# Window attention and 3x3 convolution: fewer, wider TensorE instructions, straight-line code, and the affine step on GpSimd

### What is the reference?

```python
# gn: group normalisation over 32 groups of 4 channels
v = gn(x)
g = clip((v * ac_w + ac_b) * v, 0.0, 6.0)              # affine step, product, clamp
q, k, v = qkv_w @ g                                    # 384 x 128, per pixel
# windows of 8 x 8 pixels (64 tokens), 16 heads of 8 channels
attn = softmax(q k^T * 8 ** -0.5)                      # 64 x 64 per window and head
o = attn @ v
x = x + proj_w @ o + proj_b
x = x + conv3x3(gn(x), W) + bias                       # 128 -> 128 channels, padding 1
```

### What was edited?

- `scores_t`: q_bd gets one more dimension, one copy for each half of the partitions with zeros in the other half. One matmul then contracts over all 128 partitions and writes 256 columns (32 of them for a unit) where two with 50 partitions and 128 columns each stood (64).
- `weigh`: the exponentials of the two parts of a half stay in one buffer, and there are two such buffers. The sums with ones run once for a half over 256 columns instead of once for a part over 128.
- `v_rows`: 128 tokens are the stationary side and all 128 outputs the moving one: 12 matmuls for a unit instead of 48. The eviction of v goes from two copies of 64 x 512 to four of 64 x 256.
- The two products with the reciprocal sum become one VectorE instruction of 512 columns.
- The affine step on the image (`aff`) moves from VectorE to GpSimd.
- Every turn of both stages is written out; the hardware loops are gone, and so are the semaphore increments of `settle`.
- The order of the calls in `one` is new on every engine.

```diff
-        def iterations(eng, b, one, late=None, at=1 - FIRST):
-            ...
-            with eng.Fori(0, (UNITS - 2 * FIRST) // BUFS) as t:
-                for k in range(BUFS):
-                    one(t * BUFS + (FIRST + k), (FIRST + k) % BUFS, live_at(FIRST))
+        def iterations(b, one, late=None, at=0):
+            for i in range(-FIRST, UNITS + LAST):
+                if i == at and late:
+                    late()
+                one(i, i % BUFS, lambda lead: 0 <= i + lead < UNITS)
...
# scores_t
-                                for r in range(HR):
-                                    rows = slice(64 * r, 64 * r + ROWS + 2)
-                                    at = w * 256 + h * P
-                                    mm = t_.matmul(ps[64 * c:64 * c + 64, ST_B + r, at:at + P],
-                                                   k_pl[rows, md, g, tok], q_bd[rows, md, g, :, tok],
-                                                   start=True, stop=True)
+                            mm = t_.matmul(ps[64 * c:64 * c + 64, ST_B + w, a * 256:a * 256 + 256],
+                                           k_pl[:, md, g, tok], q_bd[:, md, :, g, :, tok],
+                                           start=True, stop=True)
...
# weigh: the sums, now only for odd p
+                    if p % 2:
+                        for j in range(HJ):
+                            for k, col in strips:
+                                col += WIN * j
+                                mm = t_.matmul(ps[32 * k:32 * k + 32, PV_B + h, HALF:2 * HALF], adds[:, j, :], sums_of(h, col),
+                                               start=(j == 0), stop=(j == HJ - 1))
...
# v_rows
-                        for w in range(UW):
-                            tok = slice(w * WIN, (w + 1) * WIN)
+                    for a in range(PAIRS):
+                        tok = slice(a * P, a * P + P)
                         l_hi, l_lo = g_hi[:, md, tok], g_lo[:, md, tok]
                         for k, (lhs, rhs) in enumerate(((l_hi, r_hi), (l_lo, r_hi), (l_hi, r_lo))):
-                                for e in range(2):
-                                    mm = t_.matmul(ps[64 * e:64 * e + 64, GA, tok], lhs, rhs[:, :, e, :],
-                                                   start=(k == 0), stop=(k == 2))
+                            mm = t_.matmul(ps[:, GA, tok], lhs, rhs, start=(k == 0), stop=(k == 2))
...
# VectorE, scale
-                        v.tensor_tensor(scaled[h], ps[:, PV_B + h, 0:HALF], guess[h], ALU.mult).then_inc(scaled_out, 1)
-                        v.tensor_tensor(near[h], ps[:, PV_B + h, HALF:2 * HALF], guess[h], ALU.mult).then_inc(near_out, 1)
+                    v.tensor_tensor(quot[h].rearrange("p (s t) -> p s t", s=2), ps[:, PV_B + h, :].rearrange("p (s t) -> p s t", s=2),
+                                    guess[h].unsqueeze(1).broadcast_to([P, 2, HALF]), ALU.mult).then_inc(quot_out, 1)
...
# GpSimd
+                    if live(4):
...
+                        g.tensor_scalar(aff.rearrange("p (r c) -> p r c", r=WS), img[:, bass.ds(row, WS), bass.ds(col, UCOL)],
+                                        cf[:, A_SLOPE:A_SLOPE + 1], cf[:, A_OFF:A_OFF + 1], ALU.mult, ALU.add).then_inc(aff_done, 1)
```

More of the change, by code:

```diff
@@ L28 @@
 PAIRS = UW // 2
+EACH = UW // PAIRS
 PARTS = 3
@@ L36 @@
 FIRST = 4
+LAST = 3
 G_MAX = 6.0
@@ L105, in build @@
         res = part(5632, 512)
-        scaled = [part(6420 + HALF * h, HALF) for h in range(2)]
-        near = [part(6932 + HALF * h, HALF) for h in range(2)]
+        quot = [part(6420 + 2 * HALF * h, 2 * HALF) for h in range(2)]
+        scaled = [quot[h][:, 0:HALF] for h in range(2)]
+        near = [quot[h][:, HALF:2 * HALF] for h in range(2)]
         cx = part(0, HALO * WIDE).rearrange("p (r c) -> p r c", r=HALO)
@@ L113, in build @@
         c_out = [part(6420 + i * 1024, 1024).rearrange("p (r c) -> p r c", r=CROWS) for i in range(2)]
-        kept = [sb(f"kept{e}", [P, CROWS, SIDE]) for e in range(2)]
+        kept = [late_probs[:, e, :].rearrange("p (r c) -> p r c", r=CROWS) for e in range(2)]
         raw_qkv = part(0, 384).rearrange("p (t c) -> p t c", t=3)
@@ L188, in build, with conv_units @@
         block = ctx.enter_context(nc.Block())
[L190 to L194 removed]
+        def iterations(b, one, late=None, at=0):
+            for i in range(-FIRST, UNITS + LAST):
                 if i == at and late:
                     late()
[L197 to L212 removed]
+                one(i, i % BUFS, lambda lead: 0 <= i + lead < UNITS)
+        def conv_units(one):
+            for t in range(CUNITS):
+                one(t, t % 2, t == 0, t == CUNITS - 1)
         def peeled(i, k):
@@ L259, in _, with write, queries_in @@
             for b in range(BATCH):
+                def write(which, d, md, lo, sent):
+                    after(sp, lo, d)
+                    to = stackd[md, which]
+                    sp.dma_start(to[:, 0:2, :], qk[:, 2 * which:2 * which + 2, :]).then_inc(sent, 16)
+                    sp.dma_start(to[:, 2, :], qk[:, 1 + which, :]).then_inc(sent, 16)
+                def queries_in(d, md):
+                    after(sp, q_sent, d)
+                    after(sp, st_done, d - BUFS)
+                    after(sp, q_in, d - 1)
+                    q_rows = stackd[md, 0].rearrange("(r g j d) s t -> r j (d s) g t", r=HR, g=HG, j=HJ)
+                    for r in range(HR):
+                        for j in range(HJ):
+                            at = 64 * r + HROWS * j
+                            sp.dma_start(q_bd[at:at + HROWS, md, r, :, j, :], q_rows[r, j]).then_inc(q_in, 16)
@@ new lines, in keys_in, with maxima @@
+                def keys_in(d, md):
+                    after(sp, k_sent, d)
+                    after(sp, st_done, d - BUFS)
+                    after(sp, k_in, d - 1)
+                    k_rows = stackd[md, 1].rearrange("(r g a) s t -> r (a s) g t", r=HR, g=HG)
+                    for r in range(HR):
+                        sp.dma_start(k_pl[64 * r:64 * r + ROWS, md, :, :], k_rows[r]).then_inc(k_in, 16)
+                def maxima(d, md):
+                    after(sp, m_lo_done, d)
+                    after(sp, st_done, d - BUFS)
+                    for r in range(HR):
+                        for k in range(2):
+                            at = 64 * r + ROWS + k
+                            sp.dma_start(q_bd[at:at + 1, md, r, :, :, :].rearrange("o g j (a t) -> o (g j a) t", a=PAIRS),
+                                         m_pair[32 * r:32 * r + 32, k, :]).then_inc(m_in, 16)
@@ L279, in one @@
-                    if live(3):
[L280 to L294, removed]
@@ L362, in _, with quotient @@
             for b in range(BATCH):
+                def quotient(d, h):
+                    after(pool, quot_out, d, h + 1)
+                    after(pool, proj_done, d - 1)
+                    g.tensor_scalar(near[h], near[h], -2.0, None, ALU.add).then_inc(less_done, 1)
+                    after(pool, less_done, d, h + 1)
+                    g.tensor_tensor(o_n[:, HALF * h:HALF * h + HALF], near[h], scaled[h], ALU.mult).then_inc(o_done, 1)
                 def one(i, m, live):
                     n = i + b * UNITS
[L366 to L375, removed]
+                    if live(-3):
+                        row, col = pixels(i - 3)
+                        here = img[:, bass.ds(row, WS), bass.ds(col, UCOL)]
+                        after(pool, res_done, n - 3)
+                        g.tensor_tensor(here, here, res.rearrange("p (r c) -> p r c", r=WS), ALU.add).then_inc(x1_done, 1)
+                    if live(4):
+                        row, col = pixels(i + 4)
+                        if b and i + 4 == 0:
+                            after(pool, x_lo_done, b * CUNITS - 1)
+                        if i + 4 == 0:
+                            pool.wait_ge(coef_ready, 2 * b + 1)
+                        after(pool, gpre_done, n + 3)
+                        g.tensor_scalar(aff.rearrange("p (r c) -> p r c", r=WS), img[:, bass.ds(row, WS), bass.ds(col, UCOL)],
+                                        cf[:, A_SLOPE:A_SLOPE + 1], cf[:, A_OFF:A_OFF + 1], ALU.mult, ALU.add).then_inc(aff_done, 1)
@@ L474, in one @@
-                    if live(2):
-                        if peeled(i, -2) and b == 0:
+                    if live(2):
+                        after(act, q_done, n + 2)
+                        after(act, q_sent, n + 1)
+                        a.copy(qk[:, 1, :], ps[:, GA, :]).then_inc(q_hi_done, 1)
+                    if live(3):
+                        after(act, g32_done, n + 3)
+                        after(act, v_done, n + 3 - BUFS)
+                        a.copy(g_hi[:, (m + 3) % BUFS, :], g32).then_inc(g_hi_done, 1)
@@ L476, in one @@
+                    if live(0):
+                        exps(n, 0)
+                    if live(-1):
+                        guesses(n - 1, 1)
+                    if live(0):
+                        exps(n, 1)
```

(130 more changed lines are left out.)

272 lines of the change are left out of this document (85 added, 187 removed).

### What did one profiled run look like?

One profiled execution on the slowest core, in us unless ns is written; L12 is line 12 of the kernel. 1 busy time (PEld: TensorE's weight loads), 2 busy tenths in 40 slices (PEclk: granted clock), 3 DMA queues, 4 the chain that ended last, 5 costly groups with the idle time before them and its releaser, 6 DMA issues. The chain is left out here.

```text
span 1523.0 us, 70052 instructions
## 1 busy us (share of the span) xinstructions
PE 1089.9 (72%) x29411; PEld 662.7 (44%) x29411; DVE 1020.1 (67%) x1443; ACT 771.7 (51%) x1167; POOL 584.5 (38%) x501
## 2 busy tenths in 40 slices
PE   1378677777777877677854887786877777758876
PEld 0255455455445544233322555454545555523332
DVE  7566655565556553799996665665657556379998
ACT  1256555465555555454422665565556556544452
POOL 5123423233333333456541242432333333336655
PEclk9989978898888898799996998989899889879998
DMA  6233333333332330032333443333333323001111
GB/s 243 84 119 100 114 93 97 91 89 98 105 103 88 90 118 16 1 111 92 101 124 119 117 122 89 115 103 89 110 109 108 111 88 112 23 1 56 41 55 69
DMA packets 114959, 141.49 MB, mean 93 GB/s; under 512 B 25088, under 2 KB 91008, under 8 KB 113664
## 3 DMA queue, kind: packets, MB, share of 16 engines
q1 hardware_dynamic: 114688, 137.23, 28.6%
HBM read 67.96 MB, written 67.11 MB: 89 GB/s over the span
## 5 line engine op out<-in xcount | busy, mean ns | idle before, releaser
L658 DVE TENSOR_REDUCE m_all<-ps 128x16 f32<-128x1024 f32 x256 | 313.7, 1225 | 341.7 <-PE ps L871 341.4
L462 ACT ACTIVATE work<-ps,ws 128x1024 f32<-128x1024 f32 x256 | 284.6, 1112 | 90.8 <-PE ps L887 90.5
L378 POOL TENSOR_TENSOR g_lo<-work,g_hi 128x512 f16<-128x512 f32 x64 | 75.3, 1177 | 537.1 <-ACT g_hi L502 537.1
L912 PE MATMUL ps<-work,v_ext 128*32 128x64 f32 x8192 | 190.0, 234 | 88.5 <-issue 85.6
L920 PE MATMUL ps<-work,adds 128*32 128x128 f32 x4096 | 192.3, 291 | 49.6 <-issue 49.4
L833 PE MATMUL ps<-work,c_hi 128*128 128x512 f16 x384 | 151.2, 394 | 70.0 <-DVE work L753 69.9
L912 PEld LDWEIGHTS ps<-work,v_ext 128*32 128x32 f32 x8192 | 143.3, 117 | 114.4 <-issue 96.3
L372 POOL TENSOR_SCALAR work<-work 128x256 f32<-128x256 f32 x128 | 115.3, 901 | 197.9 <-DVE work L652 184.1
L871 PE MATMUL ps<-k_pl,q_bd 48*64 48x64 f16 x8192 | 131.7, 203 | 67.2 <-issue 46.9
L537 ACT CAST work<-work 128x640 f16<-128x640 f32 x128 | 91.9, 719 | 145.9 <-DVE work L749 114.0
L753 DVE TENSOR_TENSOR work<-work 128x640 f16<-128x640 f32 x128 | 152.1, 1192 | 3.5 <-ACT work L537 3.3
(11 more groups left out here) (124 smaller groups left out, 1932.2 us busy)
## 6 DMA issues: line engine op xcount, KB each, us to landing
stack_scratch<-work SPq DMA_DIRECT2D x128, 256.0 KB, 2.3
q_bd<-stack_scratch SPq DMA_DIRECT2D x256, 96.0 KB
k_pl<-stack_scratch SPq DMA_DIRECT2D x128, 192.0 KB, 3.6
stack_scratch<-work SPq DMA_DIRECT2D x128, 128.0 KB, 2.4
out_dram<-work SPq DMA_DIRECT2D x32, 512.0 KB, 2.6
img<-in_x_dram SPq DMA_DIRECT2D x8, 1024.0 KB, 13.8
img<-in_x_dram SPq DMA_DIRECT2D x16, 512.0 KB, 4.0
q_bd<-m_pair SPq DMA_DIRECT2D x256, 8.0 KB
```

What stands on the lines that cost most here:

```text
L462: a.activation(probs[:, p % 2, :], ps[:, ST_B:ST_B + 2, :].rearrange("p w t -> p (w t)"), ACT.Exp, scale=ws[:, R_EXP:R_EXP + 1]).then_inc( ...
L658: v.tensor_reduce(m_all[:, 0, :, p], ps[:, S_B:S_B + 2, :].rearrange("p r (a k) -> p (r a) k", k=WIN), AX.X, ALU.max).then_inc(max_done, 1)
L912: t_.matmul(ps[32 * k:32 * k + 32, PV_B + p // 2, at:at + WIN], v_pair(md, 2 * p + w, k)[:, 2 * HD * j:2 * HD * j + VC], probs[:, p % 2, c ...
```

### What were the times without the change?

| engine | busy us | share of the span | instructions |
|---|---|---|---|
| TensorE, matmul (PE) | 1089.9 | 72% | 29411 |
| TensorE, weight load (PEld) | 662.7 | 44% | 29411 |
| VectorE (DVE) | 1020.1 | 67% | 1443 |
| ScalarE (ACT) | 771.7 | 51% | 1167 |
| GpSimd (POOL) | 584.5 | 38% | 501 |

### Faster or slower?

The kernel now needs 14.4% less time.

The kernel after takes 1305.85 us (median of ten executions, 1291.78 to 1313.44) against 1524.42 us before (ten executions, 1515.58 to 1530.44). The ratio is 0.8555, with a 95% interval of 0.8521 to 0.8588: 14.4% faster, about 219 us.

What follows compares the result with a forecast made beforehand. TensorE's instruction stream was taken to bound the attention stages. Fewer matmuls (1.1 us a turn) plus dropped increments and looser waits (0.5 us) gave 1.6 us x 64, about 100 us: 1430 us, range 1350 to 1510 us.

Steps and rivals of the forecast that it cites:

- execution by itself gains next to nothing: Attention turn: v_rows saves about 0.6 us, scores_t may rise from 2.0 to 2.5 us, the sums stream as many columns.
- what bounds the kernel: Attention stages: TensorE's instruction stream, arriving too late, with idle gaps of 1.03 and 2.03 us inside blocks without waits.
- the term for the fewer matmuls: Attention turn on TensorE: about 340 matmuls a unit instead of about 450 save about 1.1 us a turn.
- the idle quarter: TensorE's idle time in an attention turn, 4.3 us, expected to shrink with the stream by a quarter.
- written-out turns change little by themselves: Loops written out as straight code: claimed to change little, with no size given.
- 0.5 us a turn for the settle increments and the looser waits on the exponentials: Attention turn: removed settle increments and looser waits on the exponentials together give perhaps 0.5 us.
- the affine step: Moved to GpSimd: VectorE sheds 0.65 us, GpSimd takes some 1.8 us and has the room.
- The convolution stage: Convolution: bound by VectorE, busy 170.30 of 183 us, and stays so.
- The other side: Attention turn: scores_t without overlap, exponential or GpSimd on TensorE's path add 0.5 us: 1560 us; slower by over 1% 0.12.
- wide transposed scores that no longer overlap: scores_t in the attention turn: may lose the overlap of two row halves, 2.0 us becoming 2.5 us.

### Why was the prediction wrong: the right engine, but the loop was put at nothing and the increments and waits at a third?

**The main cause.** TensorE stood still because its instructions came too late, and the change ended this from several sides. Before, 138 gaps with 197 us in all (from the start of one TensorE record to the start of the next; 158 us as pure idle time) lay in the middle of blocks that wait for nothing, each ending 1.0 to 1.9 us (median 1.4 us) after a 16 KB packet of instructions had landed, and 14 branches of the hardware loop cost about 4.2 us each, 58 us in all. After, 5 such gaps with 5 us are left and no branch. In the attention stage TensorE's idle time of a turn (one unit of 512 pixels, 64 in all) fell from 4.5 to 1.0 us while its busy time fell only from 12.8 to 11.7 us.

**The steps that failed.** The prediction's sum had 1.1 us a turn for fewer matmuls and 0.5 us for the increments and the waits on the exponentials, and nothing for the hardware loop. The runs showed 1.0 us, 1.4 us and 1.1 us. It also held that execution by itself gains next to nothing. TensorE's busy time fell by 42 us in the profiled executions, and it fell in the very steps that change no matmul: 29 us when the loop was written out and 13 us without the increments, while the granted clock in 150 to 400 us rose from 0.87 to 0.90 and 0.95. The prices of these two steps hold those microseconds.

**The shares, by runs.** Read one behind the other:

| kernel | us | step |
|---|---|---|
| before | 1522 | |
| turns written out | 1453 | -69 |
| and no settle increments | 1415 | -38 |
| new order and merged instructions, one buffer for the exponentials, old number of matmuls | 1424 | +8 |
| two buffers | 1370 | -53 |
| fewer, wider matmuls (the kernel after) | 1306 | -64 |

They come from three sets of runs whose kernel before differs by up to 7 us, so a step is good to about 10 us; the times behind 1415 run from 1399 to 1427 us, so the two steps beside it are good to about 15 us, and the +8 us is no more than noise. A step also holds only in this order: with one buffer the stops at packets were nearly absent (17 with 14 us), with two they were there (108 with 107 us), and the fewer matmuls then removed them. What the fewer matmuls would give with the old order or with one buffer was not run.

**Right: what bounds the kernel.** The prediction named TensorE's instruction stream, from gaps inside blocks that wait for nothing. The kernel after with its work cut into the old 441 matmuls a unit took 1370.03 us, and the gaps at packets were back, 108 with 107 us. Order and buffers were those of the kernel after. v_rows streamed twice its columns there, and about 15 of the 64 us were busy time; the other 49 us are idle time, which came back with the number of instructions. The prediction's working holds two slips that change nothing: 5233 matmuls in 200 us at 450 a unit are 17.2 us a turn and not 17.1, and the code has 441 a unit (16.9 us).

**Right in size, by luck: the term for the fewer matmuls.** The prediction gave 1.1 us a turn for them; 64 us over 64 units is 1.0 us. The rule behind it, that the idle quarter shrinks in proportion to the number of matmuls, is not what the stops did: with none of the 100 extra matmuls a unit there were 5 of them, with 36 there were 21 with 17 us, with all 100 there were 108 with 107 us. The time was nearer to proportion (20 us for the 36, 64 us for the 100), but half of those 20 us was longer busy time. I read the stops so: a packet of 256 instructions that takes longer to use up than the next takes to come costs nothing. In all, the idle time of a turn fell by 3.5 of its 4.5 us, not by a quarter.

**Wrong: "written-out turns change little by themselves".** The prediction had no term for the loop. With the attention turns written out alone, the kernel before took 1453.36 us, 69 us or 1.1 us a turn less. The trace of before held it: TensorE's longest idle times, 4.3 us at most in the stretch shown, came once in three turns, always in front of the first weighing of a turn, where the loop branches. (The convolution's loops cost nothing that can be seen: 213.7 us between the two attention stages with them, 215.5 us without; VectorE is the bound there.) The prediction looked at the stops in the middle of blocks and not at the longest one.

**Wrong: 0.5 us a turn for the settle increments and the looser waits on the exponentials.** Settle increments are increments of a semaphore that nothing waits for, 8 a turn on TensorE. The two were worth 0.6 us and 0.8 us: 38 us (26 to 54) without the increments, and 53 us for the second buffer for the exponentials, without which TensorE waits twice a turn for ScalarE, up to 1.3 us each. Together with the loop these two hold what the sum lacked: the prediction's 1.6 us a turn against 219 / 64 = 3.4 us.

**Right, and worth nothing: the affine step.** The prediction counted no gain from relieving VectorE of this step and saw room on GpSimd. With the step back on VectorE the kernel took 1305.01 us, the same. The estimate of 1.8 us for it on GpSimd, twice the 896 ns of another instruction with half the columns, was far off: its 512 columns took 776 ns there. The convolution stage stayed bound by VectorE, as forecast: 170.8 us busy in the last 183 us of the kernel after, 170.3 us before.

**The other side did not come.** As its way to a slower kernel the prediction named wide transposed scores that no longer overlap, and the exponential or GpSimd's longer list on TensorE's path. The transposed scores rose from 1.9 us busy a unit to 2.6 us (50.4 us in 19.6 turns), where 2.5 us had been allowed for, and with two buffers TensorE waits for neither engine in this stretch, 150 to 400 us of the kernel after:

```profile
L867 PE MATMUL ps<-q_bd,k_pl 128*64 128x256 f16 x632 | 50.4, 282 | 0.7 <-DMA q_bd<-m_pair 0.5
```

**What came in the stops' place.** In the 250 us of the kernel after, TensorE waits 12 times, up to 2.8 us, for the transfer that brings q (19.4 us). In the kernel before no such wait stands in that stretch. With 0.2 us of "issue" left there, instruction supply has nothing more to give; what is left is this wait and TensorE's busy time, 230 of the 250 us.

**What stays open.** What the merged VectorE product, the moved sums and the new order are worth each, on which engine the increments cost their 38 us, and how much of the gain passes through the granted clock (0.87 to 0.97 in the stretch) were not separated. The 42 us of busy time point to the clock, and 13 of them are those of the 8192 matmuls of `scores`, which the change leaves as they were (131.7 to 118.6 us); no run held the clock fixed. With the old number of matmuls the clock stood at 1.00 in the stretch and the kernel was slower, so the clock does not carry the last 64 us.

### What carries over to other kernels?

Where an engine stands idle on "issue" in the middle of a block with no wait in it, lay these gaps beside the packets of the instruction queue: if they end a constant time after a packet, the engine lacks instructions. Here fewer and wider instructions, straight-line code in place of a loop, and dropped increments then all paid (64, 69 and some 38 us). Do not scale such stops with the number of instructions: here they fell from 108 to 21 to 5 as the matmuls of a unit fell from 441 to 377 to 341, and then the next wait decided. Look at the longest idle time first, and ask whether it comes once per turn of a hardware loop.

### What was not expected of the hardware?

A taken branch of the attention stage's hardware loop cost TensorE 3.7 to 4.8 us of idle time (14 branches, 58 us), while a stop at a packet in straight code took 1.4 us on average from start to start (138 with 197 us).

VectorE's product of 512 columns with two inputs took 744 ns before and 1254 ns after, with the same operands. On the timeline of the kernel after it starts together with GpSimd's last step of the quotient, which reads two inputs as well:

```profile
255.69 0.74 POOL L363 TENSOR_TENSOR work<-work 128x256 f32<-128x256 f32 x1
255.71 1.25 DVE L677 SCALAR_TENSOR_TENSOR work<-img,cf,work 128x512 f32<-128x512 f32 x1
257.00 0.43 DVE L684 TENSOR_SCALAR work<-work 128x512 f32<-128x512 f32 x1
```

```profile
L677 DVE SCALAR_TENSOR_TENSOR work<-img,cf,work x64: 741/1254/1662, 55.6 to 1060.9; 128x512 f32<-128x512 f32 x64
```

The trace of the kernel after separates it. 54 of the 64 products start 9 to 29 ns behind that GpSimd instruction, and all of these took 1246 to 1279 ns. Six have no GpSimd instruction beside them and took 741 to 752 ns. The other four stand beside GpSimd's low part of g, 1.16 us long. In two of them GpSimd starts first and the product takes 1.66 us; in the other two the product starts first, keeps its 0.75 us, and GpSimd's instruction takes 1.71 us. One of each:

```profile
57.52 0.75 DVE L677 SCALAR_TENSOR_TENSOR work<-img,cf,work 128x512 f32<-128x512 f32 x1 [0.68 <-POOL work L379]
57.57 1.71 POOL L383 TENSOR_TENSOR g_lo<-work,g_hi 128x512 f16<-128x512 f32 x1
63.36 1.16 POOL L383 TENSOR_TENSOR g_lo<-work,g_hi 128x512 f16<-128x512 f32 x1 [3.07 <-ACT g_hi L479]
63.40 1.66 DVE L677 SCALAR_TENSOR_TENSOR work<-img,cf,work 128x512 f32<-128x512 f32 x1
```

So whichever of the two started first kept its time, and the other paid. The 0.65 us of the affine step that VectorE shed came back as 0.51 us on the product. With the step back on VectorE the product fell to 752 ns, because now the affine step stood beside GpSimd's instruction: 54 of its 64 executions did, and took 982 to 1002 ns although the step reads one tensor, while seven with nothing beside them took 536 to 546 ns.

The Trainium skill ("SBUF — State Buffer", "SBUF: two separate sides") says that VectorE and GpSimd share one pair of ports, which a VectorE instruction with two SBUF inputs needs too and which one of them locks for the whole instruction. The trace agrees that the first to start wins; in these three cases the loser paid 0.15 to 0.2 us less than the rest of the winner's time (0.51 us beside a winner that still ran 0.71 us).
